# Last row tile of a two-layer graph attention kernel: wide matmuls of high halves, low halves in another bank, split last store

**Profile.** One profiled execution on the slowest core, in us unless ns is written; L12 is line 12 of the kernel. 1 busy time (PEld: TensorE's weight loads), 2 busy tenths in 40 slices (PEclk: granted clock), 3 DMA queues, 4 the chain that ended last, 5 costly groups with the idle time before them and its releaser, 6 DMA issues.

```text
span 425.8 us, 8256 instructions
## 1 busy us (share of the span) xinstructions
PE 416.0 (98%) x2234; PEld 360.4 (85%) x2234; DVE 331.2 (78%) x626; ACT 213.8 (50%) x507; POOL 236.7 (56%) x273
## 2 busy tenths in 40 slices
PE   7999999999999999999999999999999999999994
PEld 6888888888888888888889888888888888888894
DVE  2635898888888888888554579988898989898865
ACT  3523656545454545555434355654645555555560
POOL 2100167656565666665551005886777777777672
PEclk9999999999999999999999999999999999999999
DMA  8501677666666666665420067866866676666401
GB/s 275 219 0 39 197 218 211 192 187 201 198 189 197 188 193 188 189 197 161 125 95 0 8 196 212 238 198 186 227 197 210 193 210 187 213 186 214 144 12 38
DMA packets 33399, 71.62 MB, mean 168 GB/s; under 512 B 8800, under 2 KB 12896, under 8 KB 29280
## 3 DMA queue, kind: packets, MB, share of 16 engines
q1 hardware_dynamic: 27424, 63.20, 49.0%
q10 hardware_dynamic: 5952, 8.13, 7.4%
HBM read 36.70 MB, written 2.10 MB: 91 GB/s over the span
## 4 chain that ended last, share of the span: by engine, by line
PE 88%; POOL 3%; DVE 3%; issue 2%; DMA 1%; ACT 1%; ACTq 0%; SPq 0%; POOLq 0%; DVEq 0%
PE pv L931 25%; PE scores L897 13%; PE scores L898 13%; PE scores L899 13%; PE pv L943 13%; POOL probsT_lo L280 2%; PE scores L875 2%; PE scores L877 2%; PE scores L876 2%; DMA x_all<-in_x_dram 1%; PE pv L856 1%; PE pv L857 1%; PE pv L855 1%; PE tp L837 1%; DVE bank_max L579 1%
## 5 line engine op out<-in xcount | busy, mean ns | idle before, releaser
L280 POOL TENSOR_TENSOR probsT_lo<-probsT,probsT_hi 128x512 fp32r<-128x512 f32 x124 | 161.3, 1328 | 8.3 <-ACT probsT_hi L422 4.2
L441 ACT ACTIVATE scores<-scores,neg_max 128x512 f32<-128x512 f32 x128 | 84.5, 660 | 99.0 <-DVE neg_max L584 99.0
L931 PE MATMUL pv<-wh,probsT_hi 128*128 128x512 f32 x496 | 117.8, 390 | 0.0
L931 PEld LDWEIGHTS pv<-wh,probsT_hi 128*128 128x128 f32 x496 | 92.9, 188 | 19.2
L272 POOL TENSOR_TENSOR yT_lo<-yT,yT_hi 128x256 fp32r<-128x256 f32 x32 | 23.8, 743 | 140.9 <-ACT yT_hi L403 140.9
L601 DVE TENSOR_TENSOR probs<-scores,adj_sb 128x512 f32<-128x512 f32 x128 | 82.4, 684 | 25.1 <-ACT scores L441 24.8
L579 DVE TENSOR_REDUCE bank_max<-scores 128x1 f32<-128x512 f32 x128 | 86.8, 686 | 18.7 <-PE scores L899 17.0
L897 PE MATMUL scores<-keys_hi,yT_hi 128*128 128x512 f32 x256 | 100.2, 391 | 0.3 <-DVE probs L601 0.3
L898 PE MATMUL scores<-keys_lo,yT_hi 128*128 128x512 f32 x256 | 99.9, 390 | 0.0
L899 PE MATMUL scores<-keys_hi,yT_lo 128*128 128x512 f32 x256 | 99.6, 389 | 0.0
L618 DVE STREAM_TRANSPOSE probsT<-moved 128x512 f32<-128x512 f32 x124 | 77.0, 678 | 0.1
(11 more groups left out here) (85 smaller groups left out, 365.9 us busy)
## 6 DMA issues: line engine op xcount, KB each, us to landing
adj_sb<-in_adj_dram SPq DMA_DIRECT2D x32, 1024.0 KB, 5.2
moved<-probs SPq DMA_DIRECT2D x372, 64.0 KB, 2.0
moved<-probs ACTq DMA_DIRECT2D x124, 64.0 KB, 2.7
out_dram<-normed SPq DMA_DIRECT2D x16, 128.0 KB, 4.9
moved<-in_L_gnn_W_stack_dram SPq DMA_DIRECT2D x2, 512.0 KB, 6.8
x_all<-in_x_dram SPq DMA_DIRECT2D x2, 512.0 KB, 6.5
x_all<-in_x_dram SPq DMA_DIRECT2D x1, 768.0 KB, 8.6
x_all<-in_x_dram SPq DMA_DIRECT2D x1, 256.0 KB, 3.4
```

What stands on the lines that cost most here:

```text
L280: nc.gpsimd.tensor_tensor(probsT_lo[:, j, :], probsT[:, j, :], probsT_hi[:, j, :].bitcast(F32), ALU.subtract).then_inc(probsT_split, 1)
L441: nc.scalar.activation(scores[:, c, :], scores[:, c, :], ACT.Exp, bias=neg_max[:, b:b + 1], accum_out=bank_sum[:, b, c:c + 1]).then_inc(ex ...
L931: mm = nc.tensor.matmul(pv[:, b, :], hi, wh[:, m, :], start=m == 0, stop=False)
```

**Timings so far.**

| what | value |
|---|---|
| time, median of 3 runs | 428.0 us (427.63 to 428.02) |
| profiled execution, time / span | 427.6 us / 425.8 us |
| TensorE busy | 416.0 us, 98% of the span |
| share of TensorE in the chain that ended last | 88% |
| granted TensorE clock, mean | 0.998 |
| last matmul ends, from the start of the span | 419.96 us |
| last operation of VectorE ends (the last tile is normalised) | 423.59 us |
| reciprocal on VectorE, 128x1, mean of one | 164 ns |
| addition and power on GpSimd, 128x1, mean of one | 216 and 550 ns |
| the last six stores, 128 KB each, issue to landing, smallest / median / largest | 1.7 / 1.7 / 2.0 us |

**Reference program.**

```python
def _gat_layer(x, W, adj):
    proj = x @ W                        # W is 256 x 512
    Wh, Ws = jnp.split(proj, 2, axis=-1)
    scores = Wh @ Ws.T                  # 2048 x 2048
    a = jax.nn.softmax(scores, axis=-1) * adj
    out = a @ Wh
    out = out + x
    return jax.nn.leaky_relu(out, 0.01)

def reference(x, adj, W):
    h = x
    for l in range(2):
        h = _gat_layer(h, W[l], adj)
    return _layernorm(x + h, axis=-1)   # (v - mean) / sqrt(var + 1e-05)
```

**Patch.** In the last tile of the last layer the high halves are now multiplied as in every other tile, one 512-column matmul per value tile into `pv`, and the matmuls of the low halves go to bank 0 of `tp`. A new `last_tile_high` on VectorE sums x and both halves of `pv` while TensorE works on the low halves; `last_tile` then adds the bank of low halves. The variance plus epsilon of the last tile is made on VectorE (`last_variance`), and GpSimd takes the power alone (`last_inverse_std`). The last store is cut in two halves of 64 rows, one issued by SyncE and one by ScalarE.

```diff
--- before.py
+++ after.py
@@ -97,6 +97,7 @@
         adj_loaded = [sem("adj_loaded0"), sem("adj_loaded1")]
         quads_moved = [sem(f"quads_moved{c}") for c in range(C)]
         out_stored = [sem("out_stored0"), sem("out_stored1")]
+        last_stored = [sem("last_stored0"), sem("last_stored1")]
         consts_ready = sem("consts_ready")
         wa_hi_ready = sem("wa_hi_ready")
         wa_split = sem("wa_split")
@@ -130,6 +131,8 @@
         last_transposed = sem("last_transposed")
         last_hi_ready = sem("last_hi_ready")
         last_split = sem("last_split")
+        last_terms_ready = sem("last_terms_ready")
+        last_variance_ready = sem("last_variance_ready")
         highs_used = sem("highs_used")
         lows_used = sem("lows_used")
         pv_lo_ready = sem("pv_lo_ready")
@@ -243,10 +246,14 @@
                         store_out(s - 4, s % 2)
                     else:
                         load_adj(s + 2 - T, s % 2)
-            for t in range(T - 4, T):
+            for t in range(T - 4, T - 1):
                 store_out(t, t % 2)
-            for b in range(2):
-                sp.wait_ge(out_stored[b], 16 * (T // 2))
+            sp.wait_ge(normed_ready, T)
+            sp.dma_start(out_dram[T - 1][0:P // 2, :], normed[0:P // 2, 1, :]).then_inc(last_stored[0], 16)
+            sp.wait_ge(out_stored[0], 16 * (T // 2))
+            sp.wait_ge(out_stored[1], 16 * (T // 2 - 1))
+            for i in range(2):
+                sp.wait_ge(last_stored[i], 16)
 
         @block.gpsimd
         def _(pool):
@@ -298,6 +305,12 @@
                 if not (isinstance(t, int) and t < 2):
                     pool.wait_ge(normed_ready, t - 1)
                 nc.gpsimd.tensor_tensor(inv_std[:, b:b + 1], var_eps[:, b:b + 1], minus_half[:],
+                                        ALU.pow).then_inc(inv_std_ready, 1)
+
+            def last_inverse_std():
+                pool.wait_ge(last_variance_ready, 1)
+                pool.wait_ge(normed_ready, T - 2)
+                nc.gpsimd.tensor_tensor(inv_std[:, 1:2], var_eps[:, 1:2], minus_half[:],
                                         ALU.pow).then_inc(inv_std_ready, 1)
 
             def negative_mean(t, b):
@@ -360,7 +373,7 @@
                     add_x(l, T - 2, 0)
                     add_resid(T - 2, 0)
                     inverse_std(T - 2, 0)
-                    inverse_std(T - 1, 1)
+                    last_inverse_std()
 
         @block.scalar
         def _(act):
@@ -518,6 +531,8 @@
                     for j in range(C):
                         round_last(j)
                     scale_pv_lo(l, T - 2, 0)
+                    act.wait_ge(normed_ready, T)
+                    act.dma_start(out_dram[T - 1][P // 2:P, :], normed[P // 2:P, 1, :]).then_inc(last_stored[1], 16)
                 else:
                     step(l, T - 1, 1, split_next=False, scoring=False)
                     keys_round(l + 1, 0)
@@ -665,12 +680,25 @@
                 nc.vector.tensor_scalar(normed[:, b, :], resid[:, b, :], mean_var[:, b, 0:1],
                                         inv_std[:, b:b + 1], ALU.subtract, ALU.mult).then_inc(normed_ready, 1)
 
+            def last_tile_high():
+
+                t, b = T - 1, 1
+                dve.wait_ge(highs_used, C * (LAST + 1))
+                nc.vector.scalar_tensor_tensor(out=pv_lo[:, b, :], in0=pv[:, b, D:2 * D],
+                                               scalar=inv_sum[:, b:b + 1], in1=x_all[:, L - 1, t, :],
+                                               op0=ALU.mult, op1=ALU.add).then_inc(last_terms_ready, 1)
+                dve.wait_ge(last_terms_ready, 1)
+                nc.vector.scalar_tensor_tensor(out=pv_lo[:, b, :], in0=pv[:, b, 0:D],
+                                               scalar=inv_sum[:, b:b + 1], in1=pv_lo[:, b, :],
+                                               op0=ALU.mult, op1=ALU.add).then_inc(last_terms_ready, 1)
+
             def last_tile():
                 t, b = T - 1, 1
                 g = (L - 1) * T + t
+                dve.wait_ge(last_terms_ready, 2)
                 dve.wait_ge(lows_used, C * (g + 1))
-                nc.vector.scalar_tensor_tensor(out=pv_sum[:, b, :], in0=pv[:, b, 0:D],
-                                               scalar=inv_sum[:, b:b + 1], in1=x_all[:, L - 1, t, :],
+                nc.vector.scalar_tensor_tensor(out=pv_sum[:, b, :], in0=tp[:, 0, 0:D],
+                                               scalar=inv_sum[:, b:b + 1], in1=pv_lo[:, b, :],
                                                op0=ALU.mult, op1=ALU.add).then_inc(pv_sum_ready, 1)
                 dve.wait_ge(pv_sum_ready, g + 1)
                 nc.vector.scalar_tensor_tensor(out=resid[:, b, :], in0=pv_sum[:, b, :], scalar=NEG_SLOPE,
@@ -679,6 +707,11 @@
                 dve.wait_ge(x_next_ready, g + 1)
                 nc.vector.tensor_tensor(resid[:, b, :], resid[:, b, :], x_all[:, 0, t, :],
                                         ALU.add).then_inc(resid_ready, 1)
+
+            def last_variance():
+                dve.wait_ge(mean_var_ready, T)
+                nc.vector.tensor_scalar(var_eps[:, 1:2], mean_var[:, 1, 1:2], EPS, None,
+                                        ALU.add).then_inc(last_variance_ready, 1)
 
             def step(l, s, b, values=True, finishing=True, scoring=True):
                 last = l == L - 1
@@ -756,6 +789,7 @@
                         rest_of_last(j)
                     add_values(l, T - 2, 0)
                     leaky_relu(l, T - 2, 0)
+                    last_tile_high()
                     statistics(T - 2, 0)
                     dve.wait_ge(normed_ready, T - 3)
                     normalise(T - 3, 1)
@@ -765,6 +799,7 @@
                     statistics(T - 1, 1)
                     dve.wait_ge(stats_ready, T)
                     aggregate(1)
+                    last_variance()
                     normalise(T - 2, 0)
                     normalise(T - 1, 1)
                 else:
@@ -927,11 +962,8 @@
                         pe.wait_ge(wh_split, (l + 1) * U)
                     for i in range(JB):
                         m, hi = j * JB + i, probsT_hi[:, j, i * P:(i + 1) * P]
-                        if whole:
-                            mm = nc.tensor.matmul(pv[:, b, :], hi, wh[:, m, :], start=m == 0, stop=False)
-                        else:
-                            nc.tensor.matmul(pv[:, b, 0:D], hi, wh[:, m, 0:D], start=m == 0, stop=False)
-                            mm = nc.tensor.matmul(pv[:, b, 0:D], hi, wh[:, m, D:2 * D], start=False, stop=False)
+                        mm = nc.tensor.matmul(pv[:, b, :], hi, wh[:, m, :], start=m == 0,
+                                              stop=not whole and m == T - 1)
                     mm.then_inc(highs_used, 1)
                 for j in range(C):
                     if whole:
@@ -940,7 +972,8 @@
                         pe.wait_ge(last_split, j + 1)
                     for i in range(JB):
                         m, lo = j * JB + i, probsT_lo[:, j, i * P:(i + 1) * P]
-                        mm = nc.tensor.matmul(pv[:, b, 0:D], lo, wh[:, m, 0:D], start=False, stop=m == T - 1)
+                        dst = pv[:, b, 0:D] if whole else tp[:, 0, 0:D]
+                        mm = nc.tensor.matmul(dst, lo, wh[:, m, 0:D], start=not whole and m == 0, stop=m == T - 1)
                     mm.then_inc(lows_used, 1)
 
             pe.wait_ge(consts_ready, 2)
```

**Predicted.** The prediction took TensorE as the bound until its last matmul at 419.96 us, then the last tile's chain through its store. Gains of 0.2 + 0.15 + 0 = 0.35 us gave 427.6 us, range 427.1 to 428.2 us.

**After the run.** The kernel needs nearly the same time, 0.23% more.

The changed kernel took 428.8 us in the median of 22 runs (427.96 to 430.32), the kernel before 427.9 us (427.13 to 429.18). The ratio is 1.0023, with a 95% interval of 1.0014 to 1.0031: the change made the kernel 0.9 us slower, or 0.6 to 1.3 us by the interval.

What follows compares the result with a forecast made beforehand.

Steps and rivals of the forecast that it cites:

- The chain that sets the end: After the last matmul at 419.96 us, only shortening or earlier starting the last tile's work, from sum to store, counts.
- The wide matmuls: Last tile on TensorE: sixteen 512-column matmuls replace 32 of 256 columns; low halves start 0.1 to 0.2 us earlier, 0.2 counted.
- the two new sums on VectorE: Last tile: sums of 0.48 us each just fit idle stretches of 0.85 and 0.54 us, without shortening the final work.
- The variance on VectorE: Last tile: moving the addition from GpSimd, 0.29 us there, to VectorE, about 0.16 us, gains 0.15 us.
- The store: Last store, landing 1.7 us after issue, mostly latency: halves gain 0.1 us at most or lose; nothing counted.
- The way to the other side: Last store: ScalarE's half lands 0.7 us later than a store from SyncE, outweighing the 0.35 us gain, giving 428.4 us.

**Why the prediction was wrong.**

The prediction was 427.6 us; measured were 428.8 us, outside its range of 427.1 to 428.2, and 0.9 us slower than before where 0.3 us faster was forecast. The main cause is the cut of the last store into halves of 64 rows: with nothing but this cut in the kernel before, the time rose to 1.0017 of it (1.0007 to 1.0027), 0.7 us.

- **The chain that sets the end was named rightly.** Behind the last matmul only the work of the last tile and its store count. Both losses and gains were found there or outside the span.
- **The wide matmuls: right, a little smaller.** The prediction took 0.2 us, the upper end of its own 0.1 to 0.2, for the earlier start of the chain. The low matmuls did follow 0.19 us earlier, but of that the sum of the tile got 0.13 us; with the wide matmuls alone, a kernel that leaves out the product of the high with the low halves for this tile, it got 0.20 us. The prediction's 413.92 us for the start of the narrow matmuls is that of their first weight load; its 3.84 us count from the first matmul, at 414.04 us. The forecast that the two new sums on VectorE just find room held: 0.24 us of idle time were left before the sum of the tile.
- **The variance on VectorE: the move was right, its gain too large.** The prediction took 0.15 us for moving the addition of epsilon from GpSimd to VectorE. The power on GpSimd did start 0.17 us nearer to the aggregation, but it took 0.67 us instead of 0.55. The normalisation of the tile before now ran on VectorE beside the power, where it had run beside the addition (0.29 us there, 0.19 us for the tile before it). The last normalisation started only 0.05 us nearer. The overlap is what the traces show; that it is the reason was not tried apart.
- **The store: the step that failed.** The prediction counted nothing for cutting the last store in two, since it took most of the 1.7 us from issue to landing for latency that half the bytes leave as it is. The runs showed that half the rows lengthen it. A store of 128 rows took 0.33 us to issue from SyncE and landed 1.7 us after the issue; a store of 64 rows took 0.53 us and landed 2.0 us after. From ScalarE it was 0.38 and 1.8 us with 128 rows, 0.56 and 2.3 us with 64. With nothing but the cut the span grew by 0.65 us in the median.
- **The way to the other side that it named had the size by luck, and not the cause.** It feared 0.7 us from ScalarE's queue, after transfers of 64 KB that took 2.7 us from ScalarE and 2.0 us from SyncE. With the whole last store issued by ScalarE the time was 0.9999 of before. With both halves issued by SyncE it was still 1.0017. With halves of the same bytes cut by columns, 128 rows each, from both engines, it was 0.9998. So it is neither the engine, nor two at once, nor the bytes, but the shape: 64 rows of 256 columns. Why the hardware is slower at it no run shows.
- **The page before had a hint.** Its transfers of 64 KB within the chip, 32 rows each, landed 2.0 us after their issue from SyncE, and the last stores with twice the bytes after 1.7 us. The timeline of the kernel before has the issues. One of 32 rows behind a pause of SyncE takes 0.52 us, against 0.33 us of the last stores of 128 rows, which also came behind a pause. What came just before counts too: a store of 128 rows directly behind another issue takes 0.58 us, so only issues behind a pause can be compared.

```profile
392.69 0.52 SPq L210 DMA_DIRECT2D moved<-probs  x1
```

```profile
399.76 0.59 SPq L210 DMA_DIRECT2D moved<-probs  x1
400.39 0.58 SPq L216 DMA_DIRECT2D out_dram<-normed  x1
```

- **A term that was not in the sum: time outside the span.** Time minus span, what the execution takes beyond its first to last recorded work, went from 1.88 to 2.19 us. With the last store whole again the kernel kept it (2.20 us), which gave back the 0.25 us that its span had gained: its time was 1.0008 of before (0.9999 to 1.0016). The variance on VectorE alone does not bring it (1.84 us), nor do the wide matmuls alone (1.82 us), nor does the shorter program of TensorE (padded to its old length, 2.18 us). Two more semaphores do not bring it either: the kernel with nothing but the cut store has them and stayed at 1.92 us. Eight spare copies at the end of VectorE's program brought 0.2 us. So part of it may hang on VectorE's program; which instruction or length brings the 0.3 us stays open, as do the other bank and the two added sums, which were not tried apart.

The parts together are +0.65 for the store, -0.25 for the arithmetic and +0.32 outside the span, 0.7 us of the 0.9 measured, and within its interval of 0.6 to 1.3 us. The 0.4 us by which the profiled execution of the changed kernel was late from its first load on are not counted to the change here: they arose before any changed instruction, and spans of the kernel before ran from 425.2 to 426.5 us in one comparison.

The Trainium skill, page "DMA: Bandwidth & Descriptors", section "Issuing engines are not separate DMA queues", says that transfers started by several engines run on the same 16 DMA engines, and that starting them from several engines at once saves only the time to initiate them. The traces agree: halves by columns from two engines landed 1.5 and 1.8 us after their issues of 0.33 and 0.38 us, a whole store from one after 1.7. Halves by rows were all landed 2.3 us after the first issue from two engines, and 2.7 us after it from SyncE alone, where the second issue came 0.57 us behind the first.

**What to carry to other kernels.**

Before you cut a transfer, look up in the profile what a transfer of the new shape takes to issue and to land; here 64 rows were slower than 128, and where the end waits for a store, one of 128 rows from one engine was as good as any cut. Split a change of several parts before you believe its sum: here a loss of 0.65 us in the store hid a gain of 0.25 us in the arithmetic. For gains of some tenths of a microsecond compare time minus span as well, since a gain within the span can be given back outside it.

**What was unexpected of the hardware.**

- Halving the rows of a store from 128 to 64 lengthened its issue from 0.33 to 0.53 us (SyncE, behind a pause) and its landing from 1.7 to 2.0 us. While the two halves moved, the DMA engines reached 246 GB/s at most in slices of 0.2 us, against 353 GB/s in the whole store of the tile before, though the share of busy DMA engines was nearly the same, 0.92 against 1.02. In the kernel after (stretch; length and five engines' busy time; TensorE's clock, the share of the DMA engines, GB/s):

```profile
423.80:424.00 0.20, 0.00 (x0) 0.00 (x0) 0.00 (x0) 0.00 (x0) 0.00 (x0) 1.00 1.02 353
...
425.20:425.40 0.20, 0.00 (x0) 0.00 (x0) 0.00 (x0) 0.00 (x0) 0.00 (x0) 0.50 0.92 246
```

- The power on GpSimd, 128x1, took 0.67 us beside a 128x256 normalisation on VectorE, in each of the kernels that have the variance on VectorE. The sixteen powers of the kernel before took 0.55 to 0.56 us; in one of them (419.81 to 420.36 us) VectorE began the sum of the last tile, out of PSUM, at 420.00 us. So not every operation of VectorE slows it.
- Time outside the span differed from program to program: 1.76 to 1.95 us in all executions of the kernel before that were timed beside the experiments, and 2.12 us or more in every execution with the rearranged arithmetic.
